# Gated cross-attention and feed-forward: transposed selection, query chunks over more steps, first feed-forward steps inside the context loop

### What does this kernel compute?

```python
# _L0_xattn_ref(x, context, Wq, Wk, Wv)
q = x @ Wq.T
k_raw = context @ Wk.T
v_raw = context @ Wv.T
kv = jnp.concatenate([k_raw, v_raw], axis=-1).reshape(b, m, NHEADS, HEAD_DIM, 2)
k, v = kv[..., 0], kv[..., 1]            # heads ahead of rows
q, k = _rmsnorm(q), _rmsnorm(k)
attn = softmax(einsum('bhnd,bhmd->bhnm', q, k) * scale)
out = einsum('bhnm,bhmd->bhnd', attn, v)
# _L0_ffn_ref(x, W_gate, W_qkv)
gating = softmax(x @ W_gate.T)
indicator = one_hot(argmax(gating)); top1_val = max(gating)
q, k, v = split(x @ W_qkv.T, 3)
k_shared = einsum('bth,bthd->btd', indicator, k)
v_shared = einsum('bth,bthd->btd', indicator * top1_val, v)
y = causal attention of q (16 heads) on k_shared, v_shared
# the whole
x = x + tanh(g_xattn[0]) * _L0_xattn_ref(_layernorm(x), ctx_2048, Wq, Wk, Wv)
x = x + tanh(g_ffn[0]) * _L0_ffn_ref(_layernorm(x), W_gate, W_qkv)
```

### Which lines change?

The selection now transposes each of the 8 blocks of sums whole (128 x 128) into two banks, four into XC and four into Y, shifted so that the wanted columns of each block fall beside each other; for the last tile the banks are S0 and S1. It runs one step later than before (the step with number 1 in the tile, not 0), and VectorE copies the two banks out with one semaphore count each: TensorE waits for the first ahead of the context transposes of the following step and for the second ahead of its projection. The work on x that follows on VectorE is one step later too. Two query chunks instead of three run ahead of the loop, six inside it, and a chunk's norm, its split in high and low parts, its repeat and its transposing DMA are spread over later steps; `q_sb` has four buffers for that. The feed-forward steps -4, -3 and -2 run at the ends of the last three steps with context work, 189 to 191, on TensorE, ScalarE and VectorE; the statistics that they need are made in steps 185 and 186. Some waits and buffers are adapted.

```diff
@@ -57,6 +56,10 @@
+
+        def sel_banks(t):
+            return ((XC, 0), (Y, VW)) if t < PAIRS - 1 else ((S[:, 0], 0), (S[:, 1], VW))
+
...
@@ -91,7 +94,7 @@
         xn_t = sb("xn_t", [P, 2, CT, IC, P])
-        q_sb = sb("q_sb", [P, 2, CT * H, DH])
+        q_sb = sb("q_sb", [P, 4, CT * H, DH])
         q_ms = sb("q_ms", [P, CT * H])
...
@@ -194,8 +197,8 @@
-        Q_ALONE = 3
-        FIRST = Q_ALONE - CHUNKS - 1
+        Q_ALONE = 2
+        FIRST = Q_ALONE - CHUNKS
...
@@ -204,13 +207,10 @@
-        def ffn_steps(eng, step):
-            for u in range(-4, 2):
-                step(u, u)
-            for u in range(2, PAIRS - 4):
-                step(u, u)
-            for u in range(PAIRS - 4, PAIRS):
-                step(u, u)
+        def early_ffn(u):
+            return NU - 3 <= u < NU
+
+        NORMED_AT = (PAIRS - 1) * TILES + 5
...
@@ -219,7 +219,7 @@
         def fourth(T):
-            return XK if T % 2 else S[:, 3]
+            return XK if T % 2 and T < 2 * (NU - AHEAD_P) else S[:, 3]
...
@@ -437,16 +437,18 @@
                     finish(U)
-                if u == -2:
+                if u == 0:
                     norm_root(dve, 3, 9)
...
-            ffn_steps(dve, step)
+            return step
...
                 pe.wait_ge(f_xn, T + 1)
+                if T == 0:
+                    pe.wait_ge(ctl_ready, NU)
                 for c in range(IC):
...
@@ -456,7 +458,9 @@
                 else:
-                    pe.wait_ge(got_done, PAIRS)
+                    pe.wait_ge(y_free, NU)
+                    pe.wait_ge(z_free, NU)
+                    pe.wait_ge(exp_fourth, 2 * (NU - AHEAD_P))
                 for c in range(IC):
...
@@ -482,6 +486,8 @@
                     pe.wait_ge(f_sdif, T)
+                else:
+                    pe.wait_ge(got_done, 2 * PAIRS)
                 for c in range(2):
...
@@ -588,11 +594,12 @@
                 load(u)
-            for v in range(1 - CHUNKS - 1, NU - AHEAD_N):
+            for v in range(FIRST, NU - AHEAD_N):
+                c = v - FIRST + Q_ALONE
+                if is_chunk(c - 3):
+                    queries_transposed(c - 3)
                 if is_pair(v + AHEAD_N):
                     keys_transposed(v + AHEAD_N)
-                if is_chunk(v + CHUNKS):
-                    queries_transposed(v + CHUNKS)
                 if CX_BUFS // 2 <= v + AHEAD_N + ahead < NU:
...
@@ -670,18 +677,19 @@
-            for v in range(-CHUNKS, NU - AHEAD_P + 1):
-                u = v + AHEAD_P
-                if is_chunk(v + CHUNKS):
-                    queries_rsqrt(v + CHUNKS)
+            queries_rsqrt(0)
+            for v in range(FIRST, NU - AHEAD_P + 1):
+                u, c = v + AHEAD_P, v - FIRST + Q_ALONE
+                if is_chunk(c - 3):
+                    queries_repeat(c - 3)
+                if c - 1 > 0 and is_chunk(c - 1):
+                    queries_rsqrt(c - 1)
                 if is_pair(u):
...
                     keys_rsqrt(u)
-                if is_chunk(v + CHUNKS):
-                    queries_repeat(v + CHUNKS)
             ffn_gpsimd(pool)
...
@@ -725,17 +733,18 @@
                     act.wait_ge(q_t_ready[c - 2], 32)
-                nc.scalar.copy(q4[:, c % 2, :, 0:2], q_sb[:, c % 2].rearrange("p h (o d) -> p h o d", o=1)
+                nc.scalar.copy(q4[:, c % 2, :, 0:2], q_sb[:, c % 4].rearrange("p h (o d) -> p h o d", o=1)
                                .broadcast_to((P, CT * H, 2, DH))).then_inc(q_hi, 1)
...
                     act.wait_ge(q_red, c - 1)
-                    act.wait_ge(q_lo, c - 1)
+                if c >= 4:
+                    act.wait_ge(q_lo, c - 3)
                 q = S[:, 2 + c % 2].rearrange("p (h d) -> p h d", d=DH)
                 nc.scalar.activation(q_sq[:, c % 2], q, ACT.Square, scale=DH ** -0.5).then_inc(q_sqd, 1)
-                nc.scalar.copy(q_sb[:, c % 2], q).then_inc(q_cp, 1)
+                nc.scalar.copy(q_sb[:, c % 4], q).then_inc(q_cp, 1)
...
@@ -746,12 +755,11 @@
-            for c in range(Q_ALONE):
-                rows_out(c)
-                if c > 0:
-                    queries_estimate(c - 1)
-                    queries_hi(c - 1)
-                queries_out(c)
+            rows_out(0)
+            queries_out(0)
+            rows_out(1)
+            queries_estimate(0)
+            queries_out(1)
             norm_estimate(act, 1)
...
@@ -776,6 +784,8 @@
                 act.wait_ge(sc_done, T + 1)
+                if T == 0:
+                    act.wait_ge(q_red, CHUNKS)
                 dst = prob[0:MT, T % P_BUFS, 0:3 * CHUNKS_K * N].rearrange("p (a n) -> p a n", a=3)
...
@@ -791,21 +801,22 @@
                 if n >= 2:
-                    act.wait_ge(sel_done, n // 2)
+                    act.wait_ge(sel_done, n // 2 * 2)
                 nc.scalar.copy(pvs[:, :, n % 2, 0:N], PV[:, 0:HQ * N].rearrange("p (h n) -> p h n", h=HQ)
...
             act.wait_ge(s_fill, 2)
+            ffn_step = ffn_scalar(act)
             for u in range(FIRST, NU + 1):
                 c = u - FIRST + Q_ALONE
+                if c - 1 > 0 and is_chunk(c - 1):
+                    queries_estimate(c - 1)
                 if is_chunk(c):
                     rows_out(c)
-                if is_chunk(c - 1):
-                    queries_estimate(c - 1)
                 if is_pair(u + AHEAD_P):
                     drain_projection(u + AHEAD_P, 1)
-                if is_chunk(c - 1):
-                    queries_hi(c - 1)
+                if is_chunk(c - 2):
+                    queries_hi(c - 2)
                 if is_chunk(c):
...
@@ -822,8 +833,12 @@
                     keys_estimate(u + AHEAD_P)
-            norm_estimate(act, 2)
-            ffn_scalar(act)
+                if u == NORMED_AT:
+                    norm_estimate(act, 2)
+                if early_ffn(u):
+                    ffn_step(u - NU - 1, u - NU - 1)
+            for u in range(-1, PAIRS):
+                ffn_step(u, u)
...
@@ -895,25 +910,19 @@
                 dve.wait_ge(q_cp, c + 1)
-                q = q_sb[:, c % 2]
+                q = q_sb[:, c % 4]
                 nc.vector.tensor_tensor(q, q, q_root[:].rearrange("p (h o) -> p h o", o=1)
...
                 dve.wait_ge(q_hi, c + 1)
-                hat = q_sb[:, c % 2].rearrange("p h (o d) -> p h o d", o=1)
+                hat = q_sb[:, c % 4].rearrange("p h (o d) -> p h o d", o=1)
                 parts = q4[:, c % 2]
...
             queries_ms(0)
-            queries_norm(0)
             rows_normed(2)
-            queries_lo(0)
-            queries_ms(1)
             token_stats(1)
-            queries_norm(1)
-            rows_normed(3)
-            queries_lo(1)
             norm_root(dve, 1, 3)
...
@@ -956,13 +965,16 @@
             def end_got(t):
-                dve.wait_ge(sel_done, t + 1)
                 if t > 0:
                     dve.wait_ge(att_done, t)
-                nc.vector.tensor_copy(got[:], Y[:, 0:H * VW]).then_inc(got_done, 1)
+                for b, (bank, shift) in enumerate(sel_banks(t)):
+                    dve.wait_ge(sel_done, 2 * t + b + 1)
+                    nc.vector.tensor_copy(sums[:, 16 * b:16 * b + 16],
+                                          bank[:, 0:512].rearrange("p (h r) -> p h r", r=32)[:, :, shift:shift + VW]
+                                          ).then_inc(got_done, 1)
...
             def end_reciprocal(t):
-                dve.wait_ge(got_done, t + 1)
+                dve.wait_ge(got_done, 2 * t + 2)
                 nc.vector.reciprocal(rden[:], sums[:, :, DH]).then_inc(den_done, 1)
...
@@ -983,51 +995,57 @@
             dve.wait_ge(s_tanh, 1)
+            ffn_step = ffn_vector(dve)
             for u in range(FIRST, NU + 1):
                 c = u - FIRST + Q_ALONE
-                if is_chunk(c - 1):
+                if c - 1 > 0 and is_chunk(c - 1):
                     queries_ms(c - 1)
+                if is_chunk(c - 2):
+                    queries_norm(c - 2)
+                if c + 1 > Q_ALONE and is_chunk(c + 1):
+                    rows_normed(c + 1)
+                if is_chunk(c - 3):
+                    queries_lo(c - 3)
                 t, late = u // TILES - 1, u % TILES
...
                     keys_out(u + AHEAD_P, 1, z_free)
-                if 0 <= t < PAIRS - 1 and late == 0:
-                    end_got(t)
                 if is_pair(u + AHEAD_P):
...
                     keys_norm(u + AHEAD_N)
+                if 0 <= t < PAIRS - 1 and late == 1:
+                    end_got(t)
+                if is_pair(u + AHEAD_N):
                     keys_hi(u + AHEAD_N)
                     keys_lo(u + AHEAD_N)
-                if is_chunk(c - 1):
-                    queries_norm(c - 1)
-                if is_chunk(c + 1):
-                    rows_normed(c + 1)
-                if is_chunk(c - 1):
-                    queries_lo(c - 1)
                 if is_pair(u + 1 + AHEAD_T):
...
                 if 0 <= t < PAIRS - 1:
```

(79 more changed lines are left out.)

### Where does the old version spend its time?

One profiled execution on the slowest core, in us unless ns is written; L12 is line 12 of the kernel. 1 busy time (PEld: TensorE's weight loads), 2 busy tenths in 40 slices (PEclk: granted clock), 3 DMA queues, 4 the chain that ended last, 5 costly groups with the idle time before them and its releaser, 6 DMA issues.

```text
span 1378.1 us, 61589 instructions
## 1 busy us (share of the span) xinstructions
PE 1303.8 (95%) x26218; PEld 1007.1 (73%) x26218; DVE 923.7 (67%) x1799; ACT 1150.8 (84%) x2388; POOL 655.9 (48%) x1475
## 2 busy tenths in 40 slices
PE   4679999999999999999999999999999999987997
PEld 3457777777777777777777777777777777765775
DVE  7566676766666666666676767676666666653886
ACT  3559899898989898989898989989898989874555
POOL 3354454544544454545454545455444545442443
PEclk9889999999999999999999999999999999998999
DMA  6479667995689677967796779767776788660000
GB/s 145 79 135 136 128 139 136 123 140 126 135 120 143 128 133 120 140 133 135 120 137 126 144 130 132 139 128 137 124 138 129 134 125 141 129 101 1 15 19 25
DMA packets 478891, 163.54 MB, mean 119 GB/s; under 512 B 425227, under 2 KB 478619, under 8 KB 478622
## 3 DMA queue, kind: packets, MB, share of 16 engines
q1 hardware_dynamic: 478622, 159.61, 67.6%
HBM read 52.86 MB, written 1.84 MB: 40 GB/s over the span
## 4 chain that ended last, share of the span: by engine, by line
PE 87%; ACT 5%; issue 3%; DVE 2%; POOL 2%; DMA 1%; SPq 0%; POOLq 0%; ACTq 0%
PE PV L1136 21%; PE Y L1099 20%; PE XK L1099 19%; PE S L1121 9%; PE XC L1060 7%; PE Y L1150 2%; ACT prob L780 2%; PE Y L469 2%; PE PV L515 1%; PE S L489 1%; PE XK L465 1%; PE S L504 1%; DMA gates<-in_g_ffn_dram 1%; ACT v L762 1%; PE S L1081 1%
## 5 line engine op out<-in xcount | busy, mean ns | idle before, releaser
L780 ACT ACTIVATE prob<-S 125x1344 f32<-125x1344 f32 x384 | 498.1, 1297 | 2.2 <-PE S L1121 2.2
L652 POOL COPY kp<-kp 128x1024 f16<-128x1024 f16 x192 | 200.6, 1045 | 310.2 <-DVE kp L956 310.2
L1136 PE MATMUL PV<-prob,v 125*27 125x168 f32 (+1 forms) x9216 | 336.6, 294 | 0.5 <-ACT prob L780 0.5
L1136 PEld LDWEIGHTS PV<-prob,v 125*27 125x27 f32 (+1 forms) x9216 | 259.1, 104 | 37.7 <-ACT prob L780 0.7
L921 DVE TENSOR_TENSOR ctl<-XC,cth 128x512 fp32r<-128x512 f32 x192 | 132.7, 691 | 152.2 <-ACT cth L709 152.2
L1121 PEld LDWEIGHTS S<-q_t,kt 32*128 32x128 f16 x10752 | 113.4, 91 | 130.9 <-issue 129.1
L938 DVE TENSOR_TENSOR khat<-kc,kr 128x512 f32<-128x512 f32 x192 | 152.6, 795 | 29.1 <-POOL kr L645 19.0
L1121 PE MATMUL S<-q_t,kt 32*128 32x56 f16 x10752 | 154.5, 184 | 16.8 <-issue 8.0
L926 DVE COPY kc<-XK 128x256 f32<-128x256 f32 x192 | 81.6, 425 | 128.4 <-ACT ksq L767 128.4
L638 POOL TENSOR_TENSOR kmh<-kme,c_half 128x64 f32<-128x64 f32 x192 | 66.2, 345 | 166.6 <-ACT kr L774 166.6
L1099 PE MATMUL Y<-w_hi,cth 128*128 128x512 f32 x384 | 142.7, 454 | 1.3
(11 more groups left out here) (151 smaller groups left out, 2275.4 us busy)
## 6 DMA issues: line engine op xcount, KB each, us to landing
cx<-in_ctx_dram SPq DMA_DIRECT2D x384, 125.0 KB
kt<-kp SPq DMA_TRANSPOSE x384, 4.0
xs<-in_x_dram SPq DMA_DIRECT2D x4, 448.0 KB
out_dram<-xs SPq DMA_DIRECT2D x32, 56.0 KB
wn_qkv<-in_L_ffn_W_qkv_dram SPq DMA_DIRECT2D x1, 768.0 KB, 11.1
xs<-in_x_dram SPq DMA_DIRECT2D x4, 64.0 KB
wn_q<-in_L_xattn_Wq_dram SPq DMA_DIRECT2D x1, 256.0 KB, 7.6
wn_kv<-in_L_xattn_Wk_dram SPq DMA_DIRECT2D x1, 256.0 KB, 7.2
```

Source lines behind the costliest of these rows:

```text
L652: nc.gpsimd.tensor_copy(parts[:, :, 2:4], parts[:, :, 0:2]).then_inc(kp_done, 1)
L780: nc.scalar.activation(dst, S[0:MT, 0:3, 0:CHUNKS_K * N], ACT.Exp, scale=DH ** -0.5).then_inc(exp_main, 1)
L1136: tail = nc.tensor.matmul(PV[32 * quad:32 * quad + heads * VW, at * N:(at + heads) * N], v9[0:MT, T % VB, h * VW:(h + heads) * VW], prob[0 ...
```

### What were the times without the change?

| of the kernel before | |
|---|---|
| median of three runs (lowest, highest) | 1384.29 us (1379.42, 1387.55) |
| profiled execution, and its span | 1379.85 us, 1378.1 us |
| busy TensorE / ScalarE / VectorE / GpSimd | 1303.8 / 1150.8 / 923.7 / 655.9 us |
| granted TensorE clock, mean | 0.98 |
| context transposes (L1060): busy, instructions, mean of each by these | 126.1 us, 768, 0.16 us |
| TensorE waited at the selection (L1150) for the copied sums | 7.1 us, 16 times |
| TensorE waited at the query transposes (L1069) for the normed rows | 10.0 us, 5 times |
| chain: first projection of keys; that of step 0, second part | 50.71 us; 97.57 us |
| chain: two neighbouring weighings in the loop | 244.60 us, 250.38 us (5.78 apart) |

### What was expected?

TensorE was taken as the limit in the steady loop (busy 99.43 of 100 us), with no engine full ahead of it. Selections 17, queries 13 and end 6 sum to 36 us, from 1384.29 to 1348 us; 1331 to 1366 in 8 of 10 cases.

### Faster or slower?

The edit saved 3.3% of the run time.

The changed kernel takes 1338.01 us (median of four runs, 1336.14 to 1340.92) against 1383.26 us before in the same runs: a ratio of 0.9674, 95% interval 0.964 to 0.9708. The profiled executions have spans of 1334.3 and 1378.1 us, 43.8 us apart.

A forecast was written before the change was run, and what follows sets the result against it.

The forecast's parts named there:

- The step on the selection: Context loop, TensorE's order: a selection's cost falls from about 2.6 us, saving 1.1 us each, 15 times: 17 us.
- The step on the queries: Ahead of the loop: spreading a chunk over more steps overlaps the chains, and one chunk alone is gone: 13 us off.
- The step on the end: Last loop steps: two feed-forward steps with TensorE work move inside, hiding at most 13 us; counted as 6 us.
- The warning of a cost: Last loop steps: ScalarE stands in its order for the gate's chain between exponentials, so 6 us counted, not 13.
- The way to slower: Selections stall TensorE and delay keys, 1.5 us each; gate's chain costs 20 us, queries give 13: 1413 us; slower 0.03.

### Why the prediction came out right, and which terms were off

**The main cause.** 36 us less were forecast, 1348 us, as a sum of 17 at the selections, 13 at the queries and 6 at the end. The changed kernel is 45 us faster (1383.3 to 1338.0 us), mainly because TensorE, which is busy all through the context loop (99.43 of 100 us before), lost less time at the selections: the loop from step 4 to step 185 became 28.7 us shorter. With the old selection put back alone, form and place, the kernel took 1377.0 us, 39.0 us more; with the old order of the queries alone 8.9 us more; with the early feed-forward steps undone alone 0.5 us more, which is nothing. The three sum to 48 us for 45 measured. The first is larger than what the change itself won there, since the kernel with the old selection put back has a lower clock at 7 selections and the kernel before at 3 (4 x 1.55 = 6.2 us).

**What the selection consists of.** The four combinations of form (8 matmuls of 36 columns, or 8 transposes) and place (right behind the copy of the weighed sums, or one step later) took 1377.0 us (old, old), 1357.6 (old form, new place), 1346.6 (new form, old place) and 1338.0 (new, new). The new form alone is worth 19.6 us at the new place, the new place alone 8.6 us with the new form, and 10.7 us come only when both are old. Those 10.7 us are the clock: with both old, TensorE paused 0.43 us for the sums and then ran 16 instructions on 36 columns, and in 7 of 15 selections the granted clock fell to 1.2 GHz for a part of the following projections. Each such gap was 15.8 instead of 14.2 us, and 7 x 1.55 makes 10.9. With only one of the two old the clock did not fall at any of the 15 in the traced execution. The Trainium skill says in "TensorE: Matmul & The Clock Gate", Part 4, that transposes do not count as busy for TensorE's clock as matmuls do; the runs here do not bear that out, for in this place the clock stayed at 1.00 with the transposes and fell with the matmuls; but 8 instructions on 128 columns and 16 on 36 are no even match, so they do not settle it either.

**The step on the selection: right in mechanism, too small.** The prediction put a selection at 2.6 us before, took off 1.3 us for the transposes and 0.3 us for a new wait, and wrote 1.1 us saved in each, 17 us. Its own numbers leave 1.0 us, 15 in all, so the sum should have been 34 and not 36 us. The traces have 2.58 us before in 12 gaps and about 4.1 in 3, and 1.13 after. That is 1.45 us in an ordinary gap (22 us in 15) and 3 us in those three (4.6 us more), together 26 of the 28.7 us by which the loop became shorter. Three things were off. The transposes were counted at 0.16 us each, 1.3 us together, but take 1.03 us in the loop. And 0.3 us was set aside for waiting for the first bank's copy, where the chain has 0.03 us: the second bank's transposes run while VectorE copies the first. The lower clock in three gaps wasn't looked for at all, though the profile of the kernel before has it: the gaps between weighings at 303, 668 and 958 us are 15.6 to 15.7 us and not 14.15.

**The step on the queries: right, slightly high.** 13 us were forecast from hand-overs that overlap and from one chunk less ahead of the loop. The traces give 12.8 us at the first weighing and 11.2 three steps later, and with the old order of the queries put back the kernel took 8.9 us more. Its first weighing was 10.0 us later than in the changed kernel, 6.0 of them ahead of the first projection of keys and 4.0 in the steps after it, so 2.8 of the 12.8 us belong to something else that no run shows. The chain now hangs on the transposing DMA of the queries (5.77 us), for which the first scores wait. Of the 1.6 us given back in the next three steps, 0.9 stand between the first two weighings; they are there in all six traces with the new order and in neither of the two with the old one. What TensorE waited for there the trace does not show.

**The step on the end: right in sum, wrong in cause.** 6 us were forecast: two feed-forward steps inside the loop were to hide at most 13 us, and about half of it was to be lost because ScalarE stands in its order for the gate's chain between exponentials. The end, from the weighing in loop step 187 to the feed-forward part in full swing (a projection 99.4 us ahead of the last instruction), was in fact 5.4 us shorter. But with those steps put back behind the loop the kernel took 1338.5 us and its end was even 0.8 us shorter. The early steps took 9.3 us off the start-up behind the copy of the last sums (10.7 instead of 19.9 us) and put 10.0 us on the steps ahead of it (37.5 instead of 27.5). The warning of a cost was right, at half its size and with the wrong wait. The gate's exponential was over 2.5 us before the scores that ScalarE needed next; those stood in TensorE's order behind 5.0 us of its own feed-forward matmuls, once before the last scores and once before the last weighing. The largest group of them took 3.39 us there, with a granted clock of 0.66 over the 5.0 us, and takes 1.72 us at 1.00.

So the end became shorter by something that the prediction did not name. The traces before and with only the feed-forward steps put back (53.6 and 47.4 us) divide it so: 1.8 us in the last steps of the loop, 1.7 us from the copy of the last sums to the first feed-forward transposes, where the last selection takes 1.09 instead of 2.82 us, and 2.6 us in the start-up behind them. The granted clock from that copy to full swing was 0.86 before and 1.00 there. With the norm of the first 15 tiles behind the loop too, the end was 53.6 us again: 1.2 us of waiting for its roots and 5 us of lower clock (0.80). That kernel took 1340.1 us, ratio 0.9683 (0.9649 to 0.9718) against 0.9676 (0.9651 to 0.9701), so a difference in the whole time is not shown. Why the clock was lower in those two traces, and whether it always is, stays open, and with it the cause of most of the 5.4 us.

**The way to slower** did not come about: VectorE's copies held up no transposes in the loop, and a selection added 1.13 us with no wait in front. The selection stands where its input has long been ready, and that removed the wait: at the old place the transposes waited 0.38 us each time. How much the waiting bank by bank adds was not run by itself; with one copy of all columns, 0.47 us of it stood on the chain.

The errors went in both directions: about 12 us too little for the loop, 2 to 4 us too much for the queries, and 6 us for early steps that won nothing, with 5 us found elsewhere. So it is partly luck that the 36 us forecast and the 45 us measured lie as near as they do; the term for the end came out by chance.

### What carries over to other kernels?

When one engine is full, work in its own order at a seam costs three things: its instructions, the wait for its input, and what follows from both; measure every gap of that kind and not one, since the gaps that are longer than the others show what the average hides. Choose the form that takes the full engine the least time, put it a step later than its input, and let it write two banks so that the copy out of the first can run under the second. Moving work into a stretch of half-idle engines gains nothing if it stands, in an engine's order, ahead of what the chain needs next (here 5.0 us of feed-forward matmuls ahead of the scores); look at what would wait there, not at how empty the engine is.

### What did the runs show of the hardware?

- Behind a pause of TensorE of 0.43 us and 16 matmul instructions on 36 columns the granted clock fell to 1.2 GHz in 7 of 15 places of one kernel and 3 of 15 of another, about 1.55 us each. Behind nearly the same pause (0.38 us) and transposes, and behind the same matmuls without the pause, it did so in none of 15. Why it is about every other place in the one kernel and fewer in the other is open.
- The same feed-forward projections (4 float32 instructions of 512 columns) took 1.72 us at a granted clock of 1.00 and 3.39 and 3.26 us in stretches of 0.66 and 0.67.
- A matmul of float32 on 36 columns takes two instructions of about 0.12 us, and a transpose of a whole 128 x 128 block one of 0.13 to 0.14 us: 8 of each took 1.99 us, and 1.03 us in the loop or 1.11 us behind it. The Trainium skill calls the transpose mode four times faster for float32 ("TensorE: Matmul & The Clock Gate", in its table of terms). Per column that agrees in direction; 36 against 128 columns were timed here, with fixed parts in both, so the factor itself isn't shown.
